# A pair attention, a four-way state-space scan and their norms on one core: the product dt\*u on VectorE, one more state input on GpSimd, and rebuilt attention, output norm and conv order

### Which function is being tuned?

```
x1  = x  + attention(group_norm(x))          # per row of 256: 4 heads of 32, softmax((q.k) * scale + bias)
                                             # then (weights @ v) @ Wo * sigmoid(x @ Wg)
out = x1 + ss2d(group_norm(x1)):
    xc, z = split(x @ W_in.T); xc = silu(depthwise 3x3 conv(xc))
    for 4 scan orders k:  dt = softplus(...); B, C = projections of xc
        h = exp(dt * A) * h + (dt * u) * B   # 256 channels x 16 states, 65,536 steps
        y = sum over the states of h * C, + u * D
    y = layer_norm(sum of the 4 orders) * ln_w + ln_b
    return (y * silu(z)) @ W_out.T
```

### What does the change do?

In attention VectorE adds the bias and takes the maximum in one call for each head, and clamps the gate's input; ScalarE makes the sigmoid as exp(-ln(1 + exp(-g))) in place of VectorE's reciprocals; q is written as two masked copies of full height in place of four copies of 32 rows, and the score matmuls take 64 rows of the array each. In the conv, nine projections are split 4 and 5 in place of 5 and 4. In the scan, VectorE makes dt\*u in place of GpSimd, state 10 goes back from VectorE to ScalarE, state 13 from ScalarE to GpSimd, and |dt| and the copy of the turned product are one call a tile in place of two. In the output stage ScalarE normalizes y in place of VectorE, which makes the shift -mean\*r, and the order of ScalarE's and TensorE's steps in a tile is another.

```diff
     xT, xn, xres = sb("xT", [P, J, T]), sb("xn", [P, J, T]), sb("xres", [P, J, T])
-    q = sb("q", [P, J, HEADS, T])
+    q, scale_of = sb("q", [P, J, 2, T]), sb("scale_of", [P, 2])
     k, v = sb("k", [P, J, T]), sb("v", [P, J, T // P, C])
...
                 wait(pe, k_copied, t.upto(1, 1))
-            wait(pe, biased, count(t, b - 1))
+            wait(pe, topped, count(t, b - 1))
             q0, k0 = row * N + qc * P, row * N
-            for h in range(HEADS):
-                ins = nc.tensor.matmul(S_ps[:, h, :], q[:, t.j, h, q0:q0 + P], k[:, t.j, k0:k0 + N],
-                                       start=True, stop=True)
+            for h in (0, 2, 1, 3):
+                pair = slice(h // 2 * 2 * HD, (h // 2 + 1) * 2 * HD)
+                ins = nc.tensor.matmul(S_ps[:, h, :], q[pair, t.j, h % 2, q0:q0 + P], k[pair, t.j, k0:k0 + N],
+                                       start=True, stop=True, tile_position=(h // 2 * 2 * HD, 0))
             ins.then_inc(scored, 1)
...
             wait(act, scored, count(t, 3 - 4 * J))
-            for h in range(HEADS):
-                rows = slice(h * HD, (h + 1) * HD)
-                ins = nc.scalar.activation(q[rows, t.j, h, :], pr_ps[rows, 0, :], ACT.Copy, scale=SCALE)
+            for odd in range(2):
+                ins = nc.scalar.activation(q[:, t.j, odd, :], pr_ps[:, 0, :], ACT.Copy, scale=scale_of[:, odd:odd + 1])
             ins.then_inc(q_copied, 1)
 
-        def exp_g(t):
-            wait(act, g_made, t.upto(1, 1))
-            wait(act, gated_made, t.upto(1, 1 - J))
-            nc.scalar.activation(gate[:, t.j, :], pr_ps[:, 0, :], ACT.Exp, scale=-1.0).then_inc(g_exp, 1)
+        def make_gate(t, stage):
+
+            here = gate[:, t.j, :]
+            if stage == 0:
+                wait(act, g_copied, t.upto(1, 1))
+                nc.scalar.activation(here, here, ACT.Exp, scale=-1.0).then_inc(gate_step, 1)
+            elif stage == 1:
+                wait(act, gate_step, t.upto(3, 1))
+                nc.scalar.activation(here, here, ACT.Ln, bias=1.0).then_inc(gate_step, 1)
+            else:
+                wait(act, gate_step, t.upto(3, 2))
+                nc.scalar.activation(here, here, ACT.Exp, scale=-1.0).then_inc(gate_step, 1)
 
...
                     copy_q(after)
-                if b == 0:
-                    exp_g(t)
+                if b >= 1:
+                    make_gate(t, b - 1)
 
         first, last = Tile(0, 0, J), Tile(tiles // J - 1, J - 1, J)
-        act.wait_ge(zeroed, 4)
+        act.wait_ge(scale_built, 1 + HEADS)
         copy_q(first)
...
 
-        def make_gate(t, stage):
-            if stage == 0:
-                wait(dve, g_exp, t.upto(1, 1))
-                nc.vector.tensor_scalar(gate[:, t.j, :], gate[:, t.j, :], 1.0, None, ALU.add).then_inc(gate_step, 1)
-            else:
-                part = slice((stage - 1) * P, stage * P)
-                wait(dve, gate_step, t.upto(1 + T // P, 1))
-                nc.vector.reciprocal(gate[:, t.j, part], gate[:, t.j, part]).then_inc(gate_step, 1)
-
-        def maximum(t, b):
-
+        def copy_g(t):
+            wait(dve, g_made, t.upto(1, 1))
+            wait(dve, gated_made, t.upto(1, 1 - J))
+            nc.vector.tensor_scalar(gate[:, t.j, :], pr_ps[:, 0, :], FLOOR, None, ALU.max).then_inc(g_copied, 1)
+
+        def may_maximum(t, b):
             wait(dve, scored, count(t, b))
...
             wait(dve, lowered, count(t, b - 4))
-            nc.vector.tensor_tensor(S[:, b % 2, :, :], S_ps[:, :, :], bias[:, b % KC, :, :], ALU.add)\
-              .then_inc(biased, 1)
-            wait(dve, biased, count(t, b))
-            nc.vector.tensor_reduce(top[:, b, :], S[:, b % 2, :, :], AX.X, ALU.max).then_inc(topped, 1)
+
+        def maximum(t, b):
+
+            for h in range(HEADS):
+                ins = nc.vector.tensor_tensor_reduce(out=S[:, b % 2, h, :], in0=S_ps[:, h, :], in1=bias[:, b % KC, h, :],
+                                                     scale=1.0, scalar=LOWEST, op0=ALU.add, op1=ALU.max,
+                                                     accum_out=top[:, b, h:h + 1])
+            ins.then_inc(topped, 1)
 
...
                     copy_v(t)
-                if b < BLOCKS - 1:
-                    maximum(t, b + 1)
-                    negate(t, b + 1)
-                elif after:
-                    maximum(after, 0)
-                    negate(after, 0)
+                ahead = (t, b + 1) if b < BLOCKS - 1 else (after, 0) if after else None
+                if ahead:
+                    may_maximum(*ahead)
                 if b >= 1:
...
                     invert(before, BLOCKS - 1)
+                if ahead:
+                    maximum(*ahead)
+                    negate(*ahead)
                 if b >= 2:
...
                     copy_k(after)
-                if b < 3 and before:
-                    make_gate(before, b + 2)
-                if b == 2:
-                    make_gate(t, 0)
+                if b == 0:
+                    copy_g(t)
                 if b == 0 and before and t.number() != 1:
...
                         make_gated(before)
-                    make_gate(t, 1)
...
                     if after:
-                        project(*after, range(0, 5) if pair == 0 else range(5, XCHUNKS))
+                        project(*after, range(XBANKS) if pair == 0 else range(XBANKS, XCHUNKS))
 
...
 
-    WAYS = "SVSSSGSSSGVSSSSS"
+    WAYS = "SVSSSGSSSGSSSGSS"
     by_scalar = [n for n in range(NS) if WAYS[n] == "S"]
...
 
-        def make_du(tile):
-            wait(pool, dt_made, tile.upto(2, 2))
-            wait(pool, u_loaded[tile.j], tile.turns())
-            wait(pool, du_turned, tile.upto(2, -2))
-            wait(pool, dBu_made, tile.upto(PER_V, -PER_V))
-            nc.gpsimd.tensor_tensor(du[:, tile.j, :, :], dt[:, tile.j, :, :], u[:, tile.j, :, :], ALU.mult)\
-              .then_inc(du_made, 1)
-
         def weigh_by_C(tile, n):
...
                     make_bT(*there)
-                if tile.after() and n == 8:
-                    make_du(tile.after())
-
-        first = ScanTile(0, 0, 0, NT, T)
-        make_du(first)
+
         for_scan_tiles(pool, NT, T, body)
...
 
-        def absolute(tile, half):
-            wait(act, dtraw_made, tile.upto(2, half + 1))
-            wait(act, dt_made, tile.upto(2, half - 1))
-            nc.scalar.activation(spl[:, half, :], f_ps[:, half, :], ACT.Abs).then_inc(absed, 1)
+        def absolute(tile):
+            wait(act, dtraw_made, tile.upto(2, 2))
+            wait(act, dt_made, tile.upto(2, 0))
+            nc.scalar.activation(spl[:, :, :], f_ps[:, :, :], ACT.Abs).then_inc(absed, 1)
 
...
             if stage == 0:
-                wait(act, absed, tile.upto(2, 2))
+                wait(act, absed, tile.upto(1, 1))
                 nc.scalar.activation(spl[:, :, :], spl[:, :, :], ACT.Exp, scale=-1.0).then_inc(softplus_step, 1)
...
 
-        def copy_duT(tile, part):
-            wait(act, du_turned, tile.upto(2, part + 1))
+        def copy_duT(tile):
+            wait(act, du_turned, tile.upto(2, 2))
             wait(act, bT_s_made, tile.upto(PER_S, -PER_S))
             wait(act, bT_g_made, tile.upto(PER_G, -PER_G))
-            nc.scalar.activation(duT[:, tile.j, part * 2:part * 2 + 2, :].rearrange("p c d -> p (c d)"),
-                                 f_ps[:, part, :], ACT.Copy).then_inc(duT_copied, 1)
+            nc.scalar.activation(duT[:, tile.j, :, :].rearrange("p (b c) d -> p b (c d)", b=2),
+                                 f_ps[:, :, :], ACT.Copy).then_inc(duT_copied, 1)
 
...
 
-        front = {2: (copy_xd,), 4: (lambda t: absolute(t, 0), lambda t: absolute(t, 1)),
-                 6: (lambda t: softplus(t, 0), lambda t: softplus(t, 1)),
-                 12: (lambda t: copy_duT(t, 0),), 13: (lambda t: copy_duT(t, 1),)}
+        front = {2: (copy_xd,), 4: (absolute,), 6: (lambda t: softplus(t, 0), lambda t: softplus(t, 1)),
+                 12: (copy_duT,)}
 
...
                                            in1=spl[:, half, :], op0=ALU.max, op1=ALU.add).then_inc(dt_made, 1)
+
+        def make_du(tile):
+            wait(dve, dt_made, tile.upto(2, 2))
+            wait(dve, u_loaded[tile.j], tile.turns())
+            wait(dve, du_turned, tile.upto(2, -2))
+            wait(dve, dBu_made, tile.upto(PER_V, -PER_V))
+            nc.vector.tensor_tensor(du[:, tile.j, :, :], dt[:, tile.j, :, :], u[:, tile.j, :, :], ALU.mult)\
+              .then_inc(du_made, 1)
 
...
 
-        front = {7: (lambda t: make_dt(t, 0), lambda t: make_dt(t, 1)), 9: (copy_BT,)}
+        front = {7: (lambda t: make_dt(t, 0), lambda t: make_dt(t, 1)), 8: (make_du,), 9: (copy_BT,)}
 
...
 
-        def normalize(t):
+        def make_shift(t):
             wait(dve, r_made, t.upto(1, 1))
-            wait(dve, y_turned, t.upto(1, 1 - J))
-            for q in range(Q):
```

(78 more changed lines are left out.)

### What did one profiled run look like?

One profiled execution on the slowest core, in us unless ns is written; L12 is line 12 of the kernel. 1 busy time (PEld: TensorE's weight loads), 2 busy tenths in 40 slices (PEclk: granted clock), 3 DMA queues, 4 the chain that ended last, 5 costly groups with the idle time before them and its releaser, 6 DMA issues. The chain is left out here.

```text
span 27768.6 us, 566793 instructions
## 1 busy us (share of the span) xinstructions
PE 23654.1 (85%) x165188; PEld 18815.5 (68%) x165188; DVE 26333.7 (95%) x26859; ACT 25211.4 (91%) x50927; POOL 23223.6 (84%) x10973
## 2 busy tenths in 40 slices
PE   7999887888888888888888888888888888888877
PEld 4666436777777777777777766766666666666665
DVE  6999888999999999999999999999999999999998
ACT  6777448999999999999999999999999999999963
POOL 2111007999999999999999999999999999999974
PEclk8999999999999999999999999999999999999999
DMA  5111343333333333333333333334434333334356
GB/s 166 39 39 40 99 140 116 120 120 119 119 120 120 119 119 121 119 119 119 120 120 119 126 133 134 133 133 133 134 133 134 133 133 134 133 132 133 133 163 196
DMA packets 1633936, 3414.46 MB, mean 123 GB/s; under 512 B 262497, under 2 KB 854881, under 8 KB 1625577
## 3 DMA queue, kind: packets, MB, share of 16 engines
q1 hardware_dynamic: 1542632, 3210.00, 35.2%
q0 software_dynamic: 23552, 168.85, 1.5%
q10 hardware_dynamic: 67584, 33.56, 0.4%
HBM read 2890.26 MB, written 521.67 MB: 123 GB/s over the span
## 5 line engine op out<-in xcount | busy, mean ns | idle before, releaser
L1392 DVE TENSOR_TENSOR_SCAN sc_h<-sc_dA,sc_h,sc_b_ps 128x512 f32<-128x512 f32 x16256 | 19377.1, 1259 | 145.2 <-ACT sc_dA L1314 85.7
L1242 POOL TENSOR_TENSOR sc_hC<-sc_h,sc_Cb 128x1024 f32<-128x1024 f32 x8192 | 19174.5, 2382 | 255.0 <-DVE sc_h L1392 248.8
L1314 ACT ACTIVATE sc_dA<-sc_dt,sc_A 128x512 f32<-128x512 f32 x16384 | 10677.6, 715 | 0.0
L1325 ACT ACTIVATE sc_bT_s<-sc_duT,sc_BT 128x256 f32<-128x256 f32 x24576 | 10446.9, 502 | 225.1 <-PE sc_b_ps L1478 225.1
L1499 PE MATMUL sc_y_ps<-sc_ident,sc_hC 128*128 128x128 f32 x65536 | 8883.4, 282 | 1.5 <-POOL sc_hC L1242 1.2
L1478 PE MATMUL sc_b_ps<-sc_ident,sc_bT_s 128*128 128x128 f32 x49152 | 6766.0, 278 | 2353.3 <-ACT sc_bT_s L1325 1988.6
L1478 PEld LDWEIGHTS sc_b_ps<-sc_ident,sc_bT_s 128*128 128x128 f32 x49152 | 5383.1, 141 | 4283.0 <-issue 2664.4
L1499 PEld LDWEIGHTS sc_y_ps<-sc_ident,sc_hC 128*128 128x128 f32 x65536 | 7833.6, 147 | 2.2 <-POOL sc_hC L1242 1.6
L1250 POOL TENSOR_TENSOR sc_bT_g<-sc_duT,sc_BT 128x1024 f32<-128x1024 f32 x1024 | 1961.8, 1916 | 0.0
L400 POOL TENSOR_TENSOR at_inverse_wide<-at_inverse,at_ones 128x128 f32<-128x128 f32 x512 | 205.5, 401 | 2075.2 <-DVE at_inverse L634 2075.2
L1490 PE MATMUL sc_f_ps<-sc_xd,sc_by_rows 16*128 16x512 f32 x2048 | 1193.7, 663 | 823.0 <-DVE sc_dt L1362 822.2
(11 more groups left out here) (158 smaller groups left out, 20748.6 us busy)
## 6 DMA issues: line engine op xcount, KB each, us to landing
sc_Cb<-C_scratch SPq DMA_DIRECT2D x4096, 512.0 KB, 3.7
sc_u<-u_scratch SPq DMA_DIRECT2D x512, 512.0 KB, 4.2
y_scratch<-sc_yo SPq DMA_DIRECT2D x512, 512.0 KB, 3.3
sc_yp<-y_scratch SPq DMA_DIRECT2D x256, 512.0 KB, 4.2
u_scratch<-cv_us POOLq DMA_DIRECT2D x32, 2048.0 KB, 7.1
u_scratch<-cv_uc POOLq DMA_DIRECT2D x32, 2048.0 KB, 6.6
ou_ya<-y_scratch SPq DMA_DIRECT2D x128, 512.0 KB, 4.5
ou_yb<-y_scratch SPq DMA_DIRECT2D x128, 512.0 KB, 5.5
```

The lines of the kernel that those rows point to most:

```text
L1242: nc.gpsimd.tensor_tensor(hC[:, n % NH, :, :], h[:, n, :, :], Cb[:, piece % NC, n % QS, :].unsqueeze(1).to_broadcast([P, 2, T]), ALU.mult)\
L1314: ins = nc.scalar.activation(dA[:, n % ND, half, :], dt[:, tile.j, half, :], ACT.Exp, scale=A[:, tile.k, half, n:n + 1])
L1325: ins = nc.scalar.activation(bT_s[:, (tile.j * PER_S + at) % 2, c, :], duT[:, tile.j, c, :], ACT.Copy, scale=BT[:, tile.j, c, n:n + 1])
L1392: nc.vector.tensor_tensor_scan(tile.along(h[:, n, half, :]), tile.along(dA[:, n % ND, half, :]), tile.along(b_ps[:, n % 2, half, :]), star ...
```

### What were the times without the change?

| | |
|---|---|
| time, median of 3 runs | 27759.89 us (27753.64 to 27770.44) |
| the profiled execution | 27770.18 us, its span 27768.6 us |
| busy: VectorE, ScalarE, TensorE, GpSimd | 95%, 91%, 85%, 84% |
| attention, roughly 0.4 to 3.0 ms; conv, to 4.3 ms; scan, to 26.7 ms | output stage: the rest |
| scan, line 1392, VectorE: one scan of 128x512 | 16256 recorded, 1259 ns each |
| scan, line 1378, VectorE: du times B, 128x1024, one source in PSUM | 1024, 1229 ns each |
| scan, line 1242, GpSimd: h times C, 128x1024 | 8192, 2382 ns each |
| attention, 1500 to 2500 us, line 546, ScalarE: a quarter of q copied, 32x512 | 200, 584 ns each |
| output, 26900 to 27600 us, line 1658, VectorE: y normalized, 128x256 | 360, 169.0 us busy, 531 ns each |
| output, the same stretch, line 1666, VectorE: v times silu(z), 128x1024, from SBUF | 90, 1691 ns each |

### What did the forecast say?

VectorE and TensorE bound attention (TensorE last after), nearly full GpSimd, ScalarE and VectorE the scan, VectorE the output stage. 27760 - 370 (attention) - 100 (scan) - 120 (output) - 10 (conv) = 27160 us, range 26880 to 27470.

### Did it help?

The edit cost 2.0% of the run time.

The changed kernel takes 28332.61 us (median of 4 runs, 28327.72 to 28339.78), the kernel before 27763.96 us beside it: a ratio of 1.0205, 95% interval 1.0188 to 1.0223. It is 569 us slower, where 600 us less was forecast.

What follows compares the result with a forecast made beforehand.

Steps and rivals of the forecast that it cites:

- the price of VectorE's product: Scan: VectorE's dt*u from SBUF, replacing a 1229 ns product, costs between that and the output stage's 1691 ns.
- The other side: Scan: product 2.4 us beside full GpSimd, 600 us lost; attention gains only 180 us; about 28050 us; chance of slower 0.04.
- The relief: Scan: GpSimd 0.47 us and ScalarE about 0.25 less; 0.2 us a tile off, 512 tiles, 100 us.
- Attention: Attention stage: VectorE some 6.4 us less, TensorE ends last; about 17.4 us a tile, 128 tiles save about 370 us.
- The output stage: Output stage: VectorE loses 1.9 us of normalizing; transfers limit the gain to about 1 us a tile, 120 us.
- The conv: Conv order: about 10 us saved, no working given.

### Why was the prediction wrong?

**The main cause.** VectorE's dt\*u, two sources in SBUF, waits in the scan for GpSimd, which works there almost without a pause: each of 510 products (all but the first two) ended 1.08 us after the end of a GpSimd instruction. The product took 4394 ns on the mean of 512 tiles. In a run that took its first source from PSUM (dt before its softplus), at the same place, it took 1197 ns, and the kernel 27433.55 us in place of 28332.61; 906 of the scan's 1235 us came back, and the rest goes with a wait that this run adds on TensorE. VectorE, which gave up a 1229 ns product for it, had 3.2 us more a tile and about 1 us of idle time to put it in; a scan tile went from 43.9 to 46.3 us (22484.8 and 23719.5 us over 512 tiles), and the scan lost 1235 us. With dt\*u and the state inputs put back where they were, and the rest of the change kept, the kernel took 27024.93 us, 1308 less than the change. With dt\*u moved alone, the kernel before went from 27771 to 28982 us.

The Trainium skill (SBUF — State Buffer, section "Who interferes with whom") says that a VectorE instruction with two SBUF inputs contends with a GpSimd instruction that reads SBUF, because its second input comes through a read interface that the two share, and that one with at most one SBUF input, outside the modes that use two ports, does not. These traces agree, 4394 against 1197 ns. The same page of the Trainium skill (section "SBUF: two separate sides") says that the one that starts first gets the ports for that whole instruction and that the other blocks. These traces agree as far as the running GpSimd instruction goes: the product ended 1.08 us after it at the soonest. But in 470 of 510 cases the product, already waiting, also let the next GpSimd instruction go ahead of it.

**The step that failed: the price of VectorE's product.** The forecast put it between 1229 ns and the 1691 ns that such a product takes in the output stage, and so left the scan 0.2 us a tile better. 1691 was a mean of two very different cases in a stage where GpSimd runs half the time. All of that line in the kernel before, shortest, median and longest:

```profile
L1666 DVE TENSOR_TENSOR ou_vs<-ou_v,ou_sz x128: 1224/1226/3405, 26778.4 to 27759.5; 128x1024 f32<-128x1024 f32 x128
```

The median is 1226 ns and the longest 3405. In this trace of the kernel before, 35 of the 128 took 1990 to 3405 ns, and each of these ended 1.08 us after the end of the GpSimd addition that ran at its start: the wait could be read there. In the scan GpSimd was busy 4979.74 of 5000 us, so the waiting case was the rule. The forecast took the mean and not the spread.

**The other side was named, with too small a price.** The forecast's way to a slower kernel was VectorE's product beside a full GpSimd at 2.4 us, both engines stretched by 1.2 us a tile, 28050 us in all. The direction was right. The product took 4.4, as it mostly loses a second turn of 2.35 us, which no row of the kernel before shows; GpSimd's instructions kept their length in most cases (2383 ns on the mean, 2382 before), and GpSimd lost its time by waiting for the late scan, 3.5 us a tile.

**The relief was small and could not be used.** The forecast counted 0.47 us a tile less for GpSimd and 0.25 for ScalarE, and took 0.2 us a tile off the scan. In the scan's second half GpSimd and ScalarE were busy 4668 and 4696 of 5000 us in place of 4980 and 4975, but that is mostly the longer tile, in which they wait for VectorE: by tile (5000 us hold 114.9 tiles before and 108.4 after) GpSimd's busy time went from 43.3 to 43.1 us and ScalarE's stayed at 43.3. VectorE, at 97.9% before, became the one that ended last. No run shows the whole gain of 0.2 us a tile: with the placement put back and the merged copies kept the scan gained 0.15 (78 us over 512 tiles), and with the product at 1197 ns, and a wait of TensorE's added for it, a tile of the scan's second half took 43.5 us, as before the change (5000 us by 2183 and 2182 GpSimd instructions, 19 a tile).

**Attention was right.** Forecast 17.4 us a tile and 370 us in all; measured 17.5 (57 tiles in 1000 us) and 339. The fused add-and-maximum took 414 ns against 0.42 us, the score matmuls on two halves of the array went from 7.7 to 4.5 us of busy time a tile, and TensorE, as forecast, led at 94% busy. No run took these steps apart.

**The output stage was right in size, not in its reasons:** 120 us forecast, 125 measured. VectorE's busy time fell by 2.8 us a tile (from 6.5 to 3.7) and not by the 1.9 of the normalizing alone; the rest is mostly shorter waits of its other instructions for GpSimd: the product v times silu(z) went from 1691 to 1265 ns on the mean. Transfers were forecast to limit the gain to 1 us a tile, but GpSimd's waits for them became shorter, in 700 us of the stage before and after:

```profile
POOL ou_y L1620 <- DMA ou_yb<-y_scratch: 226.1, 66, 6.1
```

```profile
POOL ou_y L1624 <- DMA ou_yb<-y_scratch: 66.6, 68, 2.3
```

What limits the stage now stays open, and that the sizes met is in part luck.

**The conv was mis-sized:** 10 us forecast, without a working, 205 measured. The fifth projection of a half had no free bank among four, so TensorE stood before the next convolution for ScalarE's copy (157.7 us in 30 waits, none of that after), and VectorE, which leads the stage, waited 225.0 us for TensorE before and 23.8 after.

### What carries over to other kernels?

Before a product moves from GpSimd to VectorE, count its SBUF sources and look at what GpSimd does at that moment: with two sources in SBUF beside a GpSimd that never pauses, it cost here its own 1.1 to 1.2 us plus the rest of the running GpSimd instruction, and in 470 of 510 cases the whole of the next (197 of 510 with the product moved alone). Read the shortest, median and longest of a group, not its mean, when the engine beside it is busy in one stage and idle in another: the row whose mean was 1691 held 65 products of about 1226 ns and 25 of 1990 to 3393. Of this change, the attention, conv and output parts, with the merged copies in the scan, are worth 2.7% (27024.93 against 27771.46 us) once the product stays on GpSimd.

### What did the runs show of the hardware that was not expected?

The wait of VectorE's dt\*u (128x1024, f32, two sources in SBUF) has two outcomes and nothing between. Either the product is served when the running GpSimd instruction ends, finishes 1.08 us after it, and the next GpSimd instruction is held and lasts 3.35 us in place of 2.35; or the next GpSimd instruction goes first at its usual 2.35 us, and the product finishes 1.08 us after that one. With the whole change 470 of 510 took the second way and 40 the first; with the product moved alone 197 took the second, 285 the first, and 28 found GpSimd between two instructions, took 1.2 us and held the next one, which then lasted 3.1. In no case did more than one GpSimd instruction go ahead of the waiting product; in the second case a pause of GpSimd followed, as the scan that it needed stood behind the product. What decides between the two was not tried.

The same product with one source in PSUM was untouched by GpSimd: 1193 to 1205 ns in all 110 cases of 5000 us.

One source in SBUF was not always safe. In the output stage of the kernel before, a tiny VectorE instruction with one tensor source and its result in SBUF, 128x4, shows the same wait:

```profile
L1652 DVE TENSOR_SCALAR ou_var<-ou_mv x128: 170/171/2347, 26769.1 to 27752.3; 128x4 f32<-128x4 f32 x128
```

In 54 of its 128 cases it took over 1.4 us, and each of these ended within 60 ns (median 25) after the end of a GpSimd addition. So read the spread of such lines too, and not only of products with two sources.
